# Attention tiles taken in groups of sixteen, with the output projection and the transposes in the banks of the maxima

**Profiler page.** One profiled execution on the slowest core, in us unless ns is written; L12 is line 12 of the kernel. 1 busy time (PEld: TensorE's weight loads), 2 busy tenths in 40 slices (PEclk: granted clock), 3 DMA queues, 4 the chain that ended last, 5 costly groups with the idle time before them and its releaser, 6 DMA issues. The chain is left out here.

```text
span 2699.7 us, 45334 instructions
## 1 busy us (share of the span) xinstructions
PE 2569.3 (95%) x12700; PEld 1493.7 (55%) x12700; DVE 1939.3 (72%) x3789; ACT 1884.6 (70%) x3323; POOL 406.6 (15%) x1356
## 2 busy tenths in 40 slices
PE   6999999999999999999999999999999999999978
PEld 3555465554755456554565545655466554665536
DVE  4887488865888568884788837888378883788725
ACT  3477866778567785777767777677866778667766
POOL 0022200221012210122001220012200222002220
PEclk9899999999999999999999999999999999999989
DMA  3000301003110031001210012100211002110001
GB/s 103 23 22 23 90 30 43 28 15 90 43 32 27 24 80 52 28 22 31 79 54 22 26 36 72 50 23 25 62 52 45 28 19 81 40 47 22 23 7 47
DMA packets 140956, 112.31 MB, mean 42 GB/s; under 512 B 9546, under 2 KB 135466, under 8 KB 140810
## 3 DMA queue, kind: packets, MB, share of 16 engines
q1 hardware_dynamic: 140810, 110.35, 14.2%
HBM read 51.60 MB, written 25.17 MB: 28 GB/s over the span
## 5 line engine op out<-in xcount | busy, mean ns | idle before, releaser
L451 ACT ACTIVATE PE_<-PS 128x512 f32<-128x512 f32 x2048 | 1042.4, 628 | 414.8 <-PE PS L964 410.7
L577 DVE TENSOR_REDUCE MP<-PS 128x1 f32<-128x512 f32 x1664 | 1014.4, 682 | 188.0 <-PE PS L880 188.0
L964 PE MATMUL PS<-QA,KA 128*128 128x512 f32 (+1 forms) x2048 | 814.7, 411 | 18.1 <-ACT PE_ L451 13.4
L880 PE MATMUL PS<-KA,QC 128*128 128x512 f32 x1664 | 682.2, 410 | 0.7 <-issue 0.7
L935 PE MATMUL PS<-PE_,V 128*32 128x512 f32 x4096 | 504.9, 601 | 8.6 <-ACT PE_ L451 8.6
L964 PEld LDWEIGHTS PS<-QA,KA 128*128 128x128 f32 x2048 | 381.1, 188 | 224.3 <-ACT PE_ L451 115.7
L880 PEld LDWEIGHTS PS<-KA,QC 128*128 128x128 f32 x1664 | 313.0, 188 | 234.8 <-issue 170.3
L1117 PE MATMUL PS<-XNT,W 96*128 96x512 f32 (+1 forms) x768 | 343.7, 598 | 2.8 <-issue 2.2
L332 POOL TENSOR_TENSOR TMP<-ST 128x4 f32<-128x4 f32 x192 | 35.9, 203 | 1719.8 <-DVE ST L612 1719.8
L572 DVE TENSOR_REDUCE MP<-PS 128x2 f32<-128x1024 f32 (+1 forms) x192 | 232.3, 1221 | 81.9 <-PE PS L874 81.4
L1153 PE MATMUL PS<-W,T 128*128 128x192 f32 x1536 | 271.6, 329 | 16.3 <-ACT T L502 12.2
(11 more groups left out here) (90 smaller groups left out, 1975.2 us busy)
## 6 DMA issues: line engine op xcount, KB each, us to landing
XL<-in_x SPq DMA_DIRECT2D x64, 384.0 KB, 3.5
XR<-in_x SPq DMA_DIRECT2D x64, 384.0 KB, 3.4
out_x<-X SPq DMA_DIRECT2D x64, 384.0 KB, 2.5
QC<-QA SPq DMA_DIRECT2D x208, 64.0 KB, 1.8
QA<-QA SPq DMA_DIRECT2D x64, 128.0 KB, 2.4
KA<-KA SPq DMA_DIRECT2D x64, 128.0 KB, 2.4
QC<-QA SPq DMA_DIRECT2D x8, 384.0 KB, 3.7
W<-in_fc SPq DMA_DIRECT2D x2, 288.0 KB
```

Of the source, the lines that this page charges most:

```text
L451: nc.scalar.activation(PE_[:, t % PS_SLOTS, :], PS[:, score_bank(j, t), :], ACT.Exp).then_inc(exp_done, 1)
L577: nc.vector.tensor_reduce(MP[:, tile, 2 * quarter + h:2 * quarter + h + 1], PS[:, bank + h, :], AX.X, ALU.max).then_inc(max_done, 1)
L880: nc.tensor.matmul(PS[:, bank + h, :], QC[:, slot * P:(slot + 1) * P], KA[:, (2 * quarter + h) * CH:(2 * quarter + h + 1) * CH], start=Tru ...
L964: nc.tensor.matmul(PS[:, score_bank(j, t), :], KA[:, t * P:(t + 1) * P], QA[:, bass.ds(j * CH, CH)], start=True, stop=True).then_inc(s2_do ...
```

**Timings so far.**

| what | value |
| --- | --- |
| median of 3 runs | 2700.51 us (2700.33 to 2703.09) |
| profiled execution: its time, its span | 2701.48 us, 2699.7 us |
| TensorE matmul (PE) busy | 2569.3 us, 95% |
| VectorE (DVE) busy | 1939.3 us, 72% |
| ScalarE (ACT) busy | 1884.6 us, 70% |
| exponentials (L451), 2048 of them | 1042.4 us busy |
| maxima of single halves (L577), 1664 of them | 1014.4 us busy |
| score products (L964), 2048, and halves (L880), 1664 | 814.7 us and 682.2 us busy |
| sums (L935), 4096 matmuls | 504.9 us busy |
| granted TensorE clock, mean | 0.991 |

**Computes.**

```python
# layer 0, for each image
q, k, v = x @ w_q, x @ w_k, x @ w_v                      # 24 columns each
beta = softmax(q @ k.T)                                  # 4096 x 4096
x = gamma * ((beta @ v) @ w_o) + x
# layer 1
xn = layer_norm(x) * norm_w + norm_b
direction = argmax(small_net(mean |gradients of xn.mean(-1)|))   # one of four scans
h = fc1(scan(xn, direction))                             # 192 -> 384
h = gelu(depthwise_conv3(h) + conv_b)
out = x + fc2(h)                                         # in scan order
```

**Patch.** Key tiles are taken in groups of sixteen, with sixteen slots of PE_, and sums follow each group. Bank 7 is a score bank throughout. The first output projection of a chunk goes to bank 0 after the first group, once VectorE has taken thirteen of the group's sixteen halves; the second goes to bank 2 after the second group, once fifteen are taken, and the transposes go to banks 0 and 1 behind it. `add_layer0` and `token_statistics` follow all eight units of their group. The stretch without halves has code of its own (`quiet`) with five score banks, in which sums trail the scores by an octet; there VectorE, not ScalarE, does the normalisation and the copies of the transposes. In the middle chunks `normalise` comes one chunk later than before. The diff is cut: hunks that only pass a bank are left out, as are most removed lines, which stand in the listing above.

```diff
+GROUP = 2 * OCT
...
-PS_SLOTS = OCT
+PS_SLOTS = GROUP
 RING = (4, 5, 7)
+QUIET = (4, 5, 2, 3, 0)
...
+        def score_bank(t):
+            return RING[t % GROUP % 3]
+        def quiet_bank(i):
+            return QUIET[i % len(QUIET)]
...
-                    if k == 1:
-                        residual(b, j)
-                if tiles < 2:
-                    residual(b, j)
+                residual(b, j)
...
+            def group(b, j, g, with_out):
+                act.wait_ge(pv_done, b * (NCH * NQ) + j * NQ + (2 * g + 2))
+                if with_out and g == 0:
+                    copy_sums(b, j - 1)
+                for t in range(g * GROUP, (g + 1) * GROUP):
+                    exponential(b, j, t, score_bank(t))
...
             def attend(b, j, with_out, with_turned):
...
+                group(b, j, 0, with_out)
+                if with_turned:
+                    for t in range(TC):
+                        normalise(b, j - 2, t)
+                group(b, j, 1, with_out)
+                if with_turned:
+                    act.wait_ge(xnt_done, b * (2 * NCH) + j * 2 - 1)
+                    maximum_row(j + 1, PS[HC:HC + 1, 0, :])
+                    copy_xnt(b, j - 2, 0, 0)
+                    copy_xnt(b, j - 2, 1, 1)
+                else:
+                    act.wait_ge(mrow_done, b * 3 + j + 2)
+                    maximum_row(j + 1, PS[0:1, 0, :])
...
+            def quiet(b):
+                for i in range(3 * GROUP):
+                    j, t = NCH - 2 + (GROUP + i) // NT, (GROUP + i) % NT
                     if t % OCT == 0:
-                        act.wait_ge(pv_done, b * (NCH * NQ) + j * NQ + (t // OCT + 2))
-                    act.wait_ge(s2_done, b * (NCH * NT) + j * NT + (t + 1))
-                    nc.scalar.activation(PE_[:, t % PS_SLOTS, :], PS[:, score_bank(j, t), :], ACT.Exp).then_inc(exp_done, 1)
...
+                        act.wait_ge(pv_done, b * (NCH * NQ) + j * NQ + (t // OCT + 1))
+                    if j == NCH - 1 and t == OCT:
+                        copy_sums(b, NCH - 2)
+                    exponential(b, j, t, quiet_bank(i))
+                    if i == OCT:
+                        act.wait_ge(xnt_done, b * (2 * NCH) + 2 * (NCH - 4) + 3)
+                        maximum_row(NCH - 1, PS[HC:HC + 1, 1, :])
...
-                with act.Fori(2, NCH - 1) as j:
+                with act.Fori(2, NCH - 2) as j:
                     attend(b, j, True, True)
-                attend(b, NCH - 1, True, True)
+                group(b, NCH - 2, 0, True)
+                quiet(b)
...
-                maxima(0, 4)
+                maxima(0, 2 * QT)
                 if with_out:
-                    add_layer0(b, j - 1, 0)
+                    add_layer0(b, j - 1, 0, 0)
                     token_statistics(b, j - 1, 0)
-                maxima(4, 8)
-                if units:
-                    join_max(b, j + 1, j * (4 * QT) + (AHEAD + 2 * QT))
-
-                    dve.wait_ge(nm_ready, b * NCH + j + 2)
-                if with_out:
-                    add_layer0(b, j - 1, 1)
-                    token_statistics(b, j - 1, 1)
-                maxima(8, 4 * QT)
+                join_max(b, j + 1, j * (4 * QT) + (AHEAD + 2 * QT))
+                dve.wait_ge(nm_ready, b * NCH + j + 2)
+                if units > 2 * QT:
+                    maxima(2 * QT, 4 * QT)
+                    if with_out:
+                        add_layer0(b, j - 1, 1, 2)
+                        token_statistics(b, j - 1, 1)
...
+            def normalise(b, j):
+                dve.wait_ge(rstd_ready, b * NCH + j + 2)
+                dve.wait_ge(xnt_done, b * (2 * NCH) + j * 2 + 2)
+                for t in range(TC):
+                    nc.vector.tensor_scalar(XN[:, t, :, 0:HC], X1[:, j * TC + t, :].rearrange("p (k c) -> p k c", k=2),
+                                            rstd[:, t:t + 1], nmr[:, t:t + 1], ALU.mult, ALU.add).then_inc(xn_ready, 1)
...
+            def quiet(b):
+                normalise(b, NCH - 4)
+                add_layer0(b, NCH - 3, 1)
+                token_statistics(b, NCH - 3, 1)
+                copy_xnt(b, NCH - 4, 0, 1)
+                copy_xnt(b, NCH - 4, 1, 7)
+                normalise(b, NCH - 3)
+                copy_xnt(b, NCH - 3, 0, 1)
+                copy_xnt(b, NCH - 3, 1, 7)
+                add_layer0(b, NCH - 2, 0)
+                add_layer0(b, NCH - 2, 1, 1)
+                token_statistics(b, NCH - 2, 0)
+                token_statistics(b, NCH - 2, 1)
+                normalise(b, NCH - 2)
+                copy_xnt(b, NCH - 2, 0, 1)
+                copy_xnt(b, NCH - 2, 1, 7)
...
-                attend(b, NCH - 1, 0, True)
+                quiet(b)
...
+            def sums(b, j, tiles):
...
+                for t in tiles:
+                    e = t % 4
                     if e == 0:
                         pe.wait_ge(exp_done, b * (NCH * NT) + j * NT + (t + 4 + 2))
...
+                                           start=(t < 4), stop=(t >= NT - 4))
+                ins.then_inc(pv_done, len(tiles) // OCT)
...
+                if u == 2 * QT and h == 0 and with_out:
+                    pe.wait_ge(x1_ready, b * (2 * NCH) + j * 2 + 1)
+                    carry(pe)
+                if u == 1 and h == 0 and not (isinstance(j, int) and j <= 1):
+                    pe.wait_ge(x1_ready, b * (2 * NCH) + j * 2)
+                    carry(pe)
+                if u == 0 and not (isinstance(j, int) and j <= 2):
+                    pe.wait_ge(xnt_a, b * (2 * NCH) + j * 2 + (h - 5))
+                    carry(pe)
+                scores_half(b, j * (4 * QT) + (AHEAD + u), h, slot, u % QT, 2 * (u % 2))
+            def group(b, j, g, with_out):
+                for i in range(GROUP):
...
+                    if i >= 3:
                         pe.wait_ge(exp_done, b * (NCH * NT) + j * NT + t)
...
+                    score(j, t, score_bank(t))
+            def halves_taken(b, j, count):
+                pe.wait_ge(max_done, b * HALVES + 2 * AHEAD + 4 + j * (8 * QT) + count)
+            def first_output(b, j):
+                halves_taken(b, j, GROUP - 3)
+                output_projection(b, j - 1, 0, 0)
+            def attend(b, j, with_out, with_turned):
+                pe.wait_ge(qm_ready, b * NCH + j + 1)
+                group(b, j, 0, with_out)
+                if with_out:
+                    first_output(b, j)
+                sums(b, j, range(GROUP))
+                group(b, j, 1, with_out)
+                halves_taken(b, j, 2 * GROUP - 2)
+                if with_out:
+                    halves_taken(b, j, 2 * GROUP - 1)
+                    output_projection(b, j - 1, 1, 2)
+                if with_turned:
+                    pe.wait_ge(nm_ready, b * NCH + j + 2)
+                    carry(pe)
+                    transpose_xn(b, j - 2, 0, 0, HC + 1)
+                    transpose_xn(b, j - 2, 1, 1)
+                else:
+                    maximum_row(b, j + 1, 0)
+                sums(b, j, range(GROUP, NT))
+            def quiet(b):
+                def scores(octet, between):
+                    for i in range(octet * OCT, (octet + 1) * OCT):
+                        j, t = NCH - 2 + (GROUP + i) // NT, (GROUP + i) % NT
+                        if i == 2:
+                            pe.wait_ge(max_done, b * HALVES + (HALVES + 4))
+                        if i >= len(QUIET):
+                            pe.wait_ge(exp_done, b * (NCH * NT) + (NCH - 2) * NT + (GROUP + i - len(QUIET) + 3))
+                        score(j, t, quiet_bank(i))
+                        if i in between:
+                            between[i]()
+                def turned(c, k, bank, rows=HC):
+                    transpose_xn(b, c, k, bank, rows)
+                def turned_with_row():
+                    pe.wait_ge(nm_ready, b * NCH + NCH)
+                    carry(pe)
+                    turned(NCH - 4, 0, 1, HC + 1)
+                def second_turned():
+                    pe.wait_ge(x1_ready, b * (2 * NCH) + 2 * (NCH - 3) + 4)
+                    carry(pe)
+                    turned(NCH - 4, 1, 7)
+                def turned_again():
+                    pe.wait_ge(xnt_a, b * (2 * NCH) + 2 * (NCH - 3))
+                    carry(pe)
+                    turned(NCH - 3, 0, 1)
+                    turned(NCH - 3, 1, 7)
+                scores(0, {3: lambda: output_projection(b, NCH - 3, 1), 6: turned_with_row, 7: second_turned})
+                scores(1, {})
+                sums(b, NCH - 2, range(2 * OCT, 3 * OCT))
+                pe.wait_ge(qm_ready, b * NCH + NCH)
+                scores(2, {2 * OCT + 7: turned_again})
+                sums(b, NCH - 2, range(3 * OCT, NT))
+                scores(3, {3 * OCT + 4: lambda: output_projection(b, NCH - 2, 0, 7, 2 * (NCH - 2)),
+                           3 * OCT + 5: lambda: output_projection(b, NCH - 2, 1, 1)})
+                sums(b, NCH - 1, range(0, OCT))
+                scores(4, {})
```

(125 more changed lines are left out.)

**Forecast.** TensorE, busy 95% of the span, was taken to bound the attention, VectorE close behind. Chunk losses of +4.9 us an image against gains in chunk 6 and the stretch netted near 0 over eight images: 2706 us, range 2676 to 2736.

**After the run.** The kernel now needs 0.83% less time.

The changed kernel takes 2678.88 us (median of 4, 2677.2 to 2680.06), against 2700.49 us for the kernel before in the same session. The ratio is 0.9917 with a 95% interval of 0.9900 to 0.9934: 21.6 us less, 0.8%. The profiled execution took 2677.2 us, its span is 2675.4 us.

What follows compares the result with a forecast made beforehand.

Steps and rivals of the forecast that it cites:

- VectorE's maxima would pace groups of sixteen: Middle chunks: scores run sixteen tiles without a pause, paced by VectorE; first group 12.9 us, second 15.2 us.
- the toll: Middle chunks: first group 1.2 us less, second 1.8 us more, so a chunk is 0.6 us longer.
- 0.52 us for a half and a score: TensorE's cost in the groups: an octet's 6.9 us less 1.9 for sums and 0.85 for the projection, over eight.
- 33 to 33.5, bound by TensorE: Stretch without halves: 36.9 us shrinks to 33 to 33.5 us with VectorE doing the normalisation and copies.
- chunk 0, put at +1.5 us an image: Start of each image: chunk 0 loses about 1.5 us, counted within the +4.9 us an image.
- the forecast's net of about zero: Whole image: chunk losses and the gains in chunk 6 and the stretch nearly cancel, times eight images.
- The lean: Whole kernel: slightly slower because new waits add up, 2706 us; chance of slower 0.45.
- terms of +4.9 and -4.6 to -5.1 us an image: Loss in chunks 0, 1 and four middle ones; gain of 1.2 us in chunk 6's first group plus the shorter stretch.
- The way named as the strongest to the other side: Halves keep up, middle chunks come out even, quiet stretch saves 4 us an image: about 2670 us; faster 0.38.

**Why the prediction was wrong.**

**The main cause.** The change makes the kernel 21.6 us faster because the stretch without halves (the products whose maxima VectorE takes), from the middle of chunk 6 to the end of chunk 7, fell from 36.93 to 31.67 us in each image. Put alone into the old chunks, the new stretch brought 37.6 us (2663.64 us against 2701.29). The groups of sixteen gave some 15 us of that back; by a ledger of one image it is 19, and the difference is in line with the clock, which fell in four images of the kernel with the new stretch alone.

**What shortened the stretch.** Two things together: ScalarE lost the normalisation and the copies of transposes (its work there fell from 31.7 to 25.2 us), and the sums trail the scores by an octet, over five score banks, so that TensorE does not stop for the last exponentials at the end of an octet (its waits there fell from 2.7 to 0.73 us). With ScalarE keeping that work the stretch took 35.0 us and the kernel 2708.14 us; with sums right behind their own octet 36.06 us and 2713.08 us. Either part alone thus left 1.9 or 0.9 us of the 5.3 an image, less than the groups of sixteen cost, so both kernels came out slower than the kernel before. The two shares can't be added. What the five banks do by themselves was not tried.

**The middle chunks.** The prediction said that VectorE's maxima would pace groups of sixteen, at 12.9 us for the first group and 15.2 for the second, against 14.1 and 13.4. That held: 12.97 and 14.95 us, a chunk of 27.92 us against 27.56. Halves come 0.60 us apart late in a group, and the second projection waits 1.06 us for the fifteenth maximum. With maxima over half their columns a chunk with groups fell to 24.95 us and a chunk with octets stayed at 27.55. So the grouping itself is worth 2.6 us a chunk to TensorE, and the pace of VectorE takes 3.0 back. The prediction had the toll but not the size of the gain beneath it: it took 0.52 us for a half and a score, an octet's mean with its waits in it, where unhindered they come 0.45 us apart.

**The step that failed.** The prediction put the stretch without halves at "33 to 33.5, bound by TensorE", from ScalarE's relief, with no working for the figure; it is 31.67 us. The term was mis-sized, and its mechanism was half of what happened: the sums that trail by an octet, without which the relief left the stretch at 36.06 us, have no term in the prediction. That TensorE alone bounds the stretch is not shown either: it counts as busy in 30.77 of 31.5 us, but before it was busy in 33.71 of 36.5, so this busy time was no floor, and eight scores in a row still start 0.34 us apart where unhindered products start 0.23 apart. How far the stretch could still shrink is open. The second term that was mis-sized is chunk 0, put at +1.5 us an image and measured at +0.54: at its start TensorE waits 0.8 us for an exponential in both kernels, VectorE catches up in that time (it is idle 0.28 us there), and the pairs of that group then come 0.49 us apart, not 0.60. These two, 1.3 to 1.8 and 1.0 us of an image, make 18 to 22 us in eight, and that turns the forecast's net of about zero into the measured gain.

**The lean.** "Slightly slower, because new waits add up" rested on no row: the wait that did come, ahead of the second projection, was already in the 15.2 us. A net of about zero, made of terms of +4.9 and -4.6 to -5.1 us an image and multiplied by eight, was too uncertain to carry it. That 2678.88 us still lies near the low end of 2676 to 2736 us says only that the range was wide. The way named as the strongest to the other side, even chunks and 4 us saved at the end, had the time about right (2670 us) by luck: the chunks did get longer, and the end saved 5.3.

**What to carry to other kernels.**

When two engines share a few banks, ask what the longest run of products between two pauses does: the engine that is second in the average (VectorE, 74% busy) sets the pace within a run when its step (0.60 us) is longer than the first one's (0.45 us), and then stands idle in the pause. Where one stretch depends on a round trip between two engines, take the load off the one and let the consumer trail the producer, in one change: here either one alone brought 0.9 or 1.9 us an image, and both together 5.3. A busy share near 100% in such a stretch is no proof that the busy engine bounds it: TensorE's busy time there fell by 2.9 us with no work taken from it. And when a forecast is a small difference of terms that repeat, size each term in its own stretch before leaning either way.

**What was not expected of the hardware.**

The granted TensorE clock fell to 0.50 for some 3 us in four of eight images of the kernel with the new stretch in the old chunks, always shortly after the one wait of 0.74 us in that stretch, and in none of the changed kernel, which has a wait of 0.73 us at the same place. The kernel before had such a fall too, in one image, right behind a wait of 0.39 us: its stretch took 38.57 us there, against 36.93. The stretches of the second image of the first of these kernels (length, PE, PEld, DVE, ACT and POOL busy, granted clock):

```profile
590.00:591.00 1.00, 0.53 (x2) 0.23 (x2) 0.75 (x3) 1.00 (x3) 0.69 (x4) 0.98 0.00 0
591.00:592.00 1.00, 1.00 (x5) 0.44 (x9) 0.00 (x0) 1.00 (x3) 1.00 (x1) 0.50 0.00 0
...
594.00:595.00 1.00, 1.00 (x9) 0.15 (x2) 0.00 (x0) 0.00 (x0) 0.00 (x0) 0.81 0.00 0
```

Ahead of it TensorE had been busy but for that wait; the sixteen sum matmuls behind it took 3.24 us, against 1.92 in the third image, 1.3 us lost, and the whole stretch took 33.3 us in the four images, against 31.65 in three of the others. That is the lower of the clock's two levels, 1.2 GHz. The Trainium skill, in "TensorE: Matmul & The Clock Gate" under "What's actually happening", has the same two levels and none between; the trace agrees, with 0.50 and 1.00 and means of both only in windows that straddle a change. Why the same wait costs the clock in one image and not in the next is open; no run here isolates it.
